# Score masks as 64 rows of the contraction, and Q and K of a batch in one tile that is held twice

## The chip, the cores and the metric

The kernel runs on one core of a Trainium2 chip. The time is device microseconds of one execution, the median of several. The core's engines are TensorE (PE in the profile; its weight loads are PEld), VectorE (DVE), ScalarE (ACT), GpSimd (POOL) and SyncE (SP), which here only issues transfers. Sixteen DMA engines move the data of the queues of SP and ACT.

## What is computed

Two transformer layers on x of 8 batches, 256 tokens, 128 features, in float32: a sliding-window attention (16 heads of 8 features), a convolution FFN with quantized weights, a linear attention without softmax (16 heads of 64), and a mixture of 16 experts. Only the first is touched:

```python
x = x + xattn0(layernorm(x), ctx)         # this case
x = x + ffn0(layernorm(x));  x = x + xattn1(layernorm(x), ctx);  x = x + moe(layernorm(x))

# xattn0, per head, in blocks of 64 queries; each block sees its own 64 keys and the 64 before them
scores = einsum('bhnrd,bhncd->bhnrc', q_blocks, k_two_blocks)
band   = (c >= r) & (c <= r + 64)          # r: query in its block, c: key among 128
valid  = band & ((block > 0) | (c >= 64))
attn   = softmax(where(valid, scores, min_float))
out    = einsum(attn, v_two_blocks)
```

## The kernel before

Everything stays in SBUF; a batch is a stage. The iteration of batch t runs three things at once: the attention of batch t (stage 1), FFN, linear attention and experts of batch t-1 (stage 2), and the projections and row scores of batch t+1. Each engine has its own program, written out by hand in the order in which its instructions run; semaphores (`have(engine, name, batch, step)`) tie them together. Iterations 0, 1, 7 and 8 are written out, and 2 to 6 are a hardware loop.

Scores in nearly float32 come from bf16 products. `proj` on ACT (L473) writes the high bf16 part of Q and K to `parts` and their full values to `qk`; POOL's `split_rem` (L403) makes the rest, ACT's `split_mid` (L479) the middle part, POOL's `split_low` (L407) the low part. `spread_parts` on SP (L271, L276) and `spread_mid` on ACT (L487) then copy the parts by DMA into Q and K, 8 partitions (one per feature) for each of six pairs of parts: 12 transfers of 64 KB, 48 contraction rows. Two more rows take minus the row maximum of each query (`spread_max`, L282).

The scores are made twice. `row_scores` (PE, eight steps, L702 and L707) has queries in the partitions; VectorE's `row_max` (L1141) reduces each step, `max_rows` (L714) turns the maxima, `max_parts` (L1148, L1150) splits them in two bf16 parts `nhl`. `key_scores` (PE, eight steps, L727 and L730) has the keys in the partitions and includes the two rows of the maximum; `exps` on ACT (L495) makes the exponentials from it, `values` (L749) multiplies them with V. In both, each PSUM bank begins with a product of the bf16 identity with a mask tile (`mask_s`, `mask_t`), onto which the score products add:

```python
pe.matmul(bank[:, :], identb[:, :], mask_t[:, min(n, 1):min(n, 1) + 1, :].broadcast_to([P, 8, WIN]),
          start=True, stop=False, skip_group_check=True)                       # L727
for h in range(8):
    last = pe.matmul(bank[:, WIN * h:WIN * h + WIN], K[:, 8 * half + h, WIN * n:WIN * n + KEYS],
                     Q[:, 8 * half + h, WIN * n:WIN * n + WIN], start=False, ...)   # L730
```

Around them in an iteration: DVE scales the FFN's input products to `hs` (L1203); ACT begins the convolution with `ffn_mid` (L514) and makes `ffn_tanh` in two halves (L521), between its exponentials; DVE finishes a half of `silu` after each (L1221); PE turns it (`ffn_turn`, L790); DVE takes the maxima (L1227), clips (L1230) and inverts, PE spreads the scale (`ffn_scale`, L797), ACT copies it (`q2b`, L527), DVE rounds (L1243, L1249), and PE multiplies by the second weight (`ffn_down`, L806).

At the start, VectorE's fills run in the order `fill_first`, `front(0)` (statistics of batch 0), `fill_masks`, `front_apply(0)` (normalizing batch 0, L1116), `fill_rest`. After the setup of the weights, `regroup` on SP (L300) copies two tiles of 8 partitions row by row, 16 transfers.

Of the kernel before, what the change touches and what calls it, by code (L numbers as in the profile page):

```python
# [16 lines left out]
BF16 = mybir.dt.bfloat16  # L17
# [4 lines left out]
P = 128  # L22
# [12 lines left out]
ROWS = len(COMBOS) * D0  # L35
# [22 lines left out]
COUNT = {"x_in": 16, "ctxT_in": 16, "ctx_in": 16, "qk_rows": 16 * 2 * len(COMBOS), "max_rows": 32, "out_st": 16,  # L58
# [15 lines left out]
def layers_kernel(nc, a, out):  # L74
    ctx = ExitStack()
    with ctx:
# [7 lines left out]
        loaded = {n: ctx.enter_context(nc.semaphore("ld_" + n)) for n in ("l0", "queries", "keys", "ffn", "l1", "sums", "moe")}  # L84
# [28 lines left out]
        w1, w2 = sb("w1_s", [P, HC * P]), sb("w2_s", [P, HC * P])  # L113
        w1q, w2q = sb("w1q", [P, HC * P], BF16), sb("w2q", [P, HC * P], BF16)
        wabs, wmean, wrec = sb("wabs", [P, 2]), sb("wmean", [P, 2]), sb("wrec", [P, 2])
        Wq, Wk, Wv, Wo = (sb(n, [P, C1, P]) for n in ("Wq_s", "Wk_s", "Wv_s", "Wo_s"))
# [4 lines left out]
        uflat, pflat = sb("uflat", [B, H1 * P]), sb("pflat", [B, H1 * P])  # L121
# [5 lines left out]
        mask_s = sb("mask_s", [P, T, KT], BF16)  # L127
        mask_t = sb("mask_t", [P, 2, WIN], BF16)
# [9 lines left out]
        ctx_all = sb("ctx_all", [P, B, S])  # L138
# [12 lines left out]
        mx = sb("mx", [P, H0, T])  # L151
        nhl = sb("nhl", [H0 * T, 2, P], BF16)
# [10 lines left out]
        hs = sb("hs", [P, HC, S + 2])  # L163
        hc = sb("hc", [P, HC, S])
        th = sb("th_s", [P, HC, S])
# [29 lines left out]
        inter = sb("inter", [P, MC, S])  # L195
# [30 lines left out]

        FILLS = ["mhalf", "eps", "pad", "ident", "identb", "K_empty", "mask_s", "mask_t", "K", "V", "denom", "ones",
                 "pick", "cparts"] + ["denom_own"] * HG
        CONSTS = ["ident", "identb"] + ["mask_s"] * 10 + ["mask_t"] * 3 + ["pick"] * PARTS
# [19 lines left out]
        def _(sp):  # L249
# [13 lines left out]
            def spread_parts(b):  # L263


                have(sp, "st_ps", b - 1)
                for part, made in enumerate(("qk_sb", "split_mid", "parts")):
                    have(sp, made, b, 0)
                    for c, (pq, _) in enumerate(COMBOS[:-1]):
                        if pq == part:  # L270
                            sp.dma_start(Q[D0 * c:D0 * c + D0, :, :], parts[:, pq, 0, :]).then_inc(sem["qk_rows"], 16)  # L271
                    if part == 0:
                        have(sp, "qk_sb", b, 1)
# [1347 lines left out]
```

## Time and profile before

| | |
|---|---|
| median of 3 runs | 480.87 us (477.0 to 481.67) |
| the profiled execution, its own time | 476.49 us |
| its span, first to last instruction | 474.8 us |
| mean granted clock of TensorE | 0.921 |
| busy of the span: PE / PEld / DVE / ACT / POOL | 84% / 61% / 70% / 37% / 24% |
| start of the kernel to the first row scores | 27.85 us |
| one middle iteration | 48.3 us |

The span is what the rows of the trace are timed in. The 1.7 us around it is the same for every version. A granted clock of 1.00 is TensorE's upper level, 2.4 GHz, and 0.50 its lower, 1.2 GHz.

### The profile page before, as it was taken

How to read it: one execution, taken by the hardware profiler on the slowest of the kernel's cores; microseconds unless marked ns; L12 is line 12 of the kernel's file. 1: busy time of each engine (PE TensorE's matmuls, PEld its weight loads, DVE VectorE, ACT ScalarE, POOL GpSimd, SP SyncE). 2: the span in 40 equal slices, each digit the busy share in tenths (PEclk: the TensorE clock that was granted, in tenths of full speed). 3: DMA queues.
4: the chain of work that ended last, by engine and by line, in shares of the span. 5: the costliest groups of instructions: out<-in, count | busy, mean ns of one | idle time of the engine just before them, and what ended most of it. 6: DMA issues, size and time to landing. Idle time of an engine off the chain costs nothing.

```text
span 474.8 us, 14063 instructions
## 1 busy us (share of the span) xinstructions
PE 396.5 (84%) x5356; PEld 291.3 (61%) x5356; DVE 334.5 (70%) x1122; ACT 174.5 (37%) x378; POOL 111.6 (24%) x182
## 2 busy tenths in 40 slices
PE   3277797798899889988998899889988998895577
PEld 2146461576587658765876577757775776485466
DVE  4935137677887788778877876789677967767463
ACT  1111340272338223823472337234633352433023
POOL 4600021012151215121522141224122401140204
PEclk9656799799999999999999989999999999978569
DMA  3750039106100510052005200440033000000000
GB/s 140 184 144 3 0 39 202 28 5 65 37 14 3 68 35 4 9 58 41 1 12 53 47 0 12 39 61 0 12 38 40 0 14 3 2 1 11 2 0 12
DMA packets 25251, 17.09 MB, mean 36 GB/s; under 512 B 2944, under 2 KB 23936, under 8 KB 25216
## 3 DMA queue, kind: packets, MB, share of 16 engines
q1 hardware_dynamic: 22176, 12.96, 16.3%
q10 hardware_dynamic: 3040, 3.67, 3.9%
q8 instruction: 22, 0.36, 0.3%
q14 instruction: 13, 0.11, 0.1%
HBM read 9.02 MB, written 1.05 MB: 21 GB/s over the span
## 4 chain that ended last, share of the span: by engine, by line
issue 33%; PE 27%; DVE 23%; POOL 9%; ACT 2%; SPq 2%; DMA 1%; DVEq 1%; POOLq 0%; ACTq 0%
POOL l_rs_s L392 4%; PE A L730 4%; PE A L727 4%; PE O L749 3%; DVE l_xn_s L1116 2%; DVE inter L1362 2%; DVE ga L1356 2%; SPq L300 2%; PE M L834 2%; DVE mx L1141 2%; POOL inter L421 1%; PE F L908 1%; POOL l_ve_s L389 1%; PE M L997 1%; PE F L876 1%
## 5 line engine op out<-in xcount | busy, mean ns | idle before, releaser
L421 POOL TENSOR_TENSOR inter<-inter,cbs 128x256 f32<-128x256 f32 x64 | 44.9, 729 | 102.3 <-ACT cbs L569 89.7
L389 POOL TENSOR_TENSOR l_ve_s<-l_mv_s,eps 128x2 f32<-128x2 f32 x32 | 6.3, 197 | 179.9 <-DVE l_mv_s L1111 179.9
L495 ACT ACTIVATE PT<-A 128x512 f32<-128x512 f32 x64 | 37.3, 595 | 18.8 <-PE A L730 17.3
L908 PE MATMUL F<-md_s,inter 128*128 128x128 f32 x288 | 42.6, 283 | 0.5 <-POOL inter L421 0.5
L1141 DVE TENSOR_REDUCE mx<-A 128x4 f32<-128x384 f32 x64 | 35.3, 552 | 9.8 <-PE A L707 9.4
L908 PEld LDWEIGHTS F<-md_s,inter 128*128 128x128 f32 x288 | 38.2, 194 | 4.5 <-POOL inter L421 2.2
L1116 DVE TENSOR_SCALAR l_xn_s<-x_s,l_mv_s,l_rs_s 128x128 f32<-128x128 f32 x64 | 25.0, 432 | 17.9 <-POOL l_rs_s L392 17.9
L834 PE MATMUL M<-PG,AT 128*128 128x128 f32 x256 | 36.8, 285 | 0.0
L561 ACT ACTIVATE gth<-M 128x256 f32<-128x256 f32 x48 | 18.4, 383 | 43.8 <-PE M L877 43.8
L702 PE MATMUL A<-mask_s,identb 128*128 128x384 bf16 x64 | 23.0, 360 | 12.7 <-DVE mx L1141 8.6
L876 PE MATMUL M<-x4T,mg_s 128*128 128x256 f32 x96 | 33.2, 429 | 0.2 <-DVE inter L1362 0.2
L834 PEld LDWEIGHTS M<-PG,AT 128*128 128x128 f32 x256 | 32.8, 198 | 0.5
L825 PE MATMUL F<-BV,G 128*128 128x512 f32 x64 | 31.3, 593 | 0.0
L877 PE MATMUL M<-x4T,mu_s 128*128 128x256 f32 x96 | 29.9, 395 | 0.0
L730 PEld LDWEIGHTS A<-Q,K 50*128 50x128 bf16 x512 | 18.7, 96 | 15.7 <-issue 15.7
L537 ACT ACTIVATE PG<-F 128x512 f32<-128x512 f32 x32 | 19.1, 598 | 25.1 <-PE F L825 25.1
L727 PE MATMUL A<-mask_t,identb 128*128 128x512 bf16 x64 | 25.4, 396 | 2.9 <-DMA Q<-nhl 2.7
L730 PE MATMUL A<-Q,K 50*128 50x64 bf16 x512 | 26.4, 193 | 0.0
L707 PEld LDWEIGHTS A<-K,Q 48*32 48x32 bf16 x1024 | 14.0, 97 | 17.5 <-issue 17.5
L707 PE MATMUL A<-K,Q 48*32 48x96 bf16 x1024 | 24.4, 218 | 0.0
L403 POOL TENSOR_TENSOR rem<-qk,parts_s 128x512 f32<-128x512 f32 x8 | 9.3, 1158 | 60.9 <-ACT qk L473 60.9
L392 POOL TENSOR_TENSOR l_rs_s<-l_ve_s,mhalf 128x2 f32<-128x2 f32 x32 | 22.3, 697 | 3.3 <-POOL l_ve_s L389 1.4
(241 smaller groups left out, 864.5 us busy)
## 6 DMA issues: line engine op xcount, KB each, us to landing
Q<-parts_s SPq DMA_DIRECT2D x40, 64.0 KB
K<-parts_s SPq DMA_DIRECT2D x40, 64.0 KB
x_s<-in_x SPq DMA_DIRECT2D x8, 128.0 KB, 2.2
ctxT_s<-in_ctxT SPq DMA_DIRECT2D x8, 128.0 KB, 2.2
ctx_all<-in_ctxT SPq DMA_DIRECT2D x1, 1024.0 KB, 9.3
ctxn<-in_ctx SPq DMA_DIRECT2D x8, 128.0 KB, 2.2
out<-y SPq DMA_DIRECT2D x8, 128.0 KB, 1.9
mg_s<-in_mg SPq DMA_DIRECT2D x1, 576.0 KB, 6.7
```

The lines of the kernel that those rows point to most:

```text
L392: pool.tensor_tensor(lrs[p][:, :], lve[p][:, :], mhalf[:, :], ALU.pow).then_inc(sem[p + "_rs"], 1)
L421: pool.tensor_tensor(inter[:, c, :], inter[:, c, :], cbs[:, c % 4, :], ALU.mult)\
L495: nc.scalar.activation(PT[:, n % 2, 8 * (k % 2):8 * (k % 2) + 8, :].rearrange("p h q -> p (h q)"), A[k % 2][:, :], ACT.Exp).then_inc(sem[" ...
L707: tile = pe.matmul(bank[QT * j:QT * j + QT, KT * h:KT * h + KT], Q[0:ROWS, HG * hg + h, q0:q0 + QT], K[0:ROWS, HG * hg + h, q0:q0 + KT], s ...
L727: pe.matmul(bank[:, :], identb[:, :], mask_t[:, min(n, 1):min(n, 1) + 1, :].broadcast_to([P, 8, WIN]), start=True, stop=False, skip_group_ ...
L730: last = pe.matmul(bank[:, WIN * h:WIN * h + WIN], K[:, 8 * half + h, WIN * n:WIN * n + KEYS], Q[:, 8 * half + h, WIN * n:WIN * n + WIN], ...
L825: pe.matmul(F[1 - k % 2][:, :], G[:, :], BV[:, 4 * k:4 * k + 4, :], start=True, stop=True)\
L834: pe.matmul(MB[0][:, 0:P], AT[:, h, :], PG[:, h, :], start=(h == 0), stop=False)
L876: pe.matmul(bank[:, 0:S], mg[:, c, :], x4T[:, :], start=True, stop=True)
L908: last = pe.matmul(Y[:, P * t:P * t + P], inter[:, c, P * t:P * t + P], md[:, c, :], start=(c == 0 and t == 0), stop=(c == MC - 1), skip_g ...
L1116: v.tensor_scalar(xn[p][:, t, :], src[:, t, :], lmv[p][:, t, 0:1], lrs[p][:, t:t + 1], ALU.subtract, ALU.mult).then_inc(sem[p + "_xn"], 1)
L1141: v.tensor_reduce(mx[:, HG * hg:HG * hg + HG, t], A[(k + 1) % 2][:, 0:HG * KT] .rearrange("p (h c) -> p h c", c=KT), AX.X, ALU.max).then_i ...
```

## The change

The mask products go. 64 more contraction rows take their place: the query side of these rows holds a 64x64 identity in each block of 64 queries (row r is 1 for query r), and the key side holds what is to be added to the score of query r and each key (0 or -1e30). The contraction becomes 64 mask rows, 48 part rows and 2 rows of the maximum, 114 in all (112 in `row_scores`).

A block's own keys and the keys before it need different masks, so the same key needs two sets of mask rows: the keys are held twice, one copy for even and one for odd blocks (`key_column` picks). Q and both copies of K are columns of one tile of 832 columns and 16 heads, and there are two such tiles, `QK[0]` and `QK[1]`, for even and odd batches. The mask rows are made once in `mrows` (5 selects on POOL) and copied to all 16 heads of both tiles by two transfers on SP, ahead of batch 0's parts. The parts of a batch are now 16 transfers, all on SP, one of them of 128 KB; they wait for the key scores of batch t-2 and no longer of t-1. ACT issues none.

Moved as well: `qk_proj` from after key-score step 3 to after step 1; ACT's `proj` from after the second tanh into two passes, before and after the first tanh; the loops take two batches per round. The maxima are turned as 16 partitions of 256 in place of 32 of 128. Several setup tiles share their space with tiles that are used later (`hs`, `hct`, `inter`), so ACT waits for `regroup` ahead of iteration 1, as VectorE did and does inside it.

```diff
+MROWS = WIN
+PROWS = MROWS + len(COMBOS) * D0
+KROWS = PROWS + 2
+KE = WIN
+QC = KE + S
+KO = QC + S
+QKC = KO + S
...
-        Q = sb("Q", [ROWS + 2, H0, S], BF16)
-        K = sb("K", [ROWS + 2, H0, WIN + S], BF16)
+        QK = [sb(f"QK{i}", [KROWS, H0, QKC], BF16) for i in range(2)]
...
+        def key_column(q0):
+            return q0 if q0 // WIN % 2 == 0 else KO - WIN + q0
...
-            def spread_parts(b):
+            def spread_parts(b, o):
-                have(sp, "st_ps", b - 1)
+                have(sp, "st_ps", b - 2)
+                have(sp, "qk_sb", b, 1)
+                for part, made in enumerate((None, "split_mid", "parts")):
+                    if made:
+                        have(sp, made, b)
+                    for c, (pq, pk) in enumerate(COMBOS):
+                        rows = slice(MROWS + D0 * c, MROWS + D0 * c + D0)
+                        if pq == part and pk == part:
+                            sp.dma_start(QK[o][rows, :, KE:KO], parts[:, part, :, :]).then_inc(sem["qk_rows"], 16)
+                        elif pq == part:
+                            sp.dma_start(QK[o][rows, :, QC:KO], parts[:, part, 1, :]).then_inc(sem["qk_rows"], 16)
+                        elif pk == part:
+                            sp.dma_start(QK[o][rows, :, KE:QC], parts[:, part, 0, :]).then_inc(sem["qk_rows"], 16)
                         if pk == part:
+                            sp.dma_start(QK[o][rows, :, KO:QKC], parts[:, part, 0, :]).then_inc(sem["qk_rows"], 16)
...
+            wait_made(sp, s_fill, FILLS, "QK")
+            wait_made(sp, s_const, CONSTS, "mrows")
+            for qk_ in QK:
+                sp.dma_start(qk_[0:MROWS, :, :], mrows[:, None, :].broadcast_to([MROWS, H0, QKC]))\
+                    .then_inc(loaded["masks"], 16)
...
                 if stage1:
                     exps(t, 0, 2)
+                if nxt:
+                    proj(t + 1, True)
                 if stage2:
                     ffn_tanh(t - 1, 0)
+                if nxt:
+                    proj(t + 1, False)
                 if stage1:
                     exps(t, 2, 4)
                 if stage2:
                     ffn_tanh(t - 1, 1)
-                if nxt:
-                    proj(t + 1)
...
             iteration(0, stage2=False)
+            act.wait_ge(s_rows, 16 * 2 * B)
             iteration(1)
...
-                pe.matmul(bank[:, :], identb[:, :], mask_t[:, min(n, 1):min(n, 1) + 1, :].broadcast_to([P, 8, WIN]),
-                          start=True, stop=False, skip_group_check=True)
+                k0, q0 = key_column(WIN * n), QC + WIN * n
                 for h in range(8):
-                    last = pe.matmul(bank[:, WIN * h:WIN * h + WIN], K[:, 8 * half + h, WIN * n:WIN * n + KEYS],
+                    last = pe.matmul(bank[:, WIN * h:WIN * h + WIN], QK[o][:, 8 * half + h, k0:k0 + KEYS],
+                                     QK[o][:, 8 * half + h, q0:q0 + WIN], start=True, stop=True, ...)
...
-                v.tensor_scalar(nhl[:, 0, :], A[1][0:H0 * T, 0:P], -1.0, None, ALU.mult).then_inc(sem["max_hi"], 1)
+                v.tensor_scalar(nhl[:, 0, :], A[1][0:H0, 0:S], -1.0, None, ALU.mult).then_inc(sem["max_hi"], 1)
...
             def fill_masks():
-                put("K_empty", K[:, :, 0:WIN], 0.0)
-                put("mask_s", mask_s[:, :, :], 0.0)
-                put("mask_t", mask_t[:, :, :], 0.0)
+                put("mrows", mrows[:, WIN:], 0.0)
+                put("mrows_pad", mrows[:, 0:WIN], MASKED)
+                for qk_ in QK:
+                    put("QK", qk_[MROWS:KROWS, :, 0:WIN], 0.0)
+                    put("QK", qk_[96:KROWS, :, WIN:], 1.0)
             def fill_rest():
-                put("K", K[32:ROWS + 2, :, WIN:], 1.0)
```

## Rows read from the trace of the kernel before

**Rows 1.** Busy time by stage: a middle iteration (length, PE, PEld, DVE, ACT, POOL, clock, DMA)

```profile
188.60:236.90 48.30, 44.22 (x658) 33.00 (x656) 38.15 (x132) 20.94 (x46) 12.91 (x21) 1.00 0.20 27
```

**Rows 2.** Chain that ended last, in that iteration: start, us, what

```profile
198.20 1.02 PE F L790 x8
...
201.57 0.66 PE F L797 x4
```

**Rows 3.** Timeline of PE, that iteration: start, us, instructions, [idle before]

```profile
190.92 0.38 PE L727 MATMUL A<-mask_t,identb 128*128 128x512 bf16 x1
191.23 0.40 PE L730 MATMUL A<-Q,K 50*128 50x64 bf16 x8
...
217.06 0.33 PE L702 MATMUL A<-mask_s,identb 128*128 128x384 bf16 x1
...
221.92 0.34 PE L702 MATMUL A<-mask_s,identb 128*128 128x384 bf16 x1 [1.69 <-DVE mx L1141]
```

**Rows 4.** Timeline of ACT, that iteration

```profile
192.77 1.06 ACT L495 ACTIVATE PT<-A 128x512 f32<-128x512 f32 x2
193.73 0.63 ACT L521 ACTIVATE th_s<-hc 128x512 f32<-128x512 f32 x1
194.25 1.18 ACT L495 ACTIVATE PT<-A 128x512 f32<-128x512 f32 x2
...
195.97 0.48 ACT L473 ACTIVATE parts_s<-M,bqs 128x256 bf16<-128x256 f32 x1
196.34 0.47 ACT L473 ACTIVATE parts_s<-M,columns_s 128x256 bf16<-128x256 f32 x1
```

**Rows 5.** Timeline of DVE, that iteration

```profile
195.98 0.69 DVE L1221 SCALAR_TENSOR_TENSOR hc<-th_s,hc 128x512 f32<-128x512 f32 x1 [0.47 <-ACT th_s L521]
198.82 1.29 DVE L1227 TENSOR_REDUCE am<-F 128x1 f32<-128x512 f32 x2 [2.15 <-PE F L790]
200.14 0.56 DVE L1230 TENSOR_SCALAR cl<-am 128x2 f32<-128x2 f32 x1
...
235.07 0.28 DVE L1148 TENSOR_SCALAR nhl<-A 32x128 bf16<-32x128 f32 x1 [0.40 <-PE A L714]
```

**Rows 6.** Timeline of POOL, that iteration

```profile
199.52 1.16 POOL L407 TENSOR_TENSOR parts_s<-rem,parts_s 128x512 bf16<-128x512 f32 x1 [0.74 <-ACT parts_s L479]
```

**Rows 7.** Timeline of all engines, start of the kernel

```profile
6.21 0.48 DVE L1378 MEMSET K<- 50x512 uint32 x1
...
7.32 0.61 DVE L1116 TENSOR_SCALAR l_xn_s<-x_s,l_mv_s,l_rs_s 128x128 f32<-128x128 f32 x2 [0.45 <-POOL l_rs_s L392]
...
8.84 3.47 DVE L1378 MEMSET K<- 18x4096 bf16 x1 [0.91 <-issue]
...
12.76 2.17 SPq L271 DMA_DIRECT2D Q<-parts_s  x3
...
27.85 0.10 PEld L702 LDWEIGHTS A<-mask_s,identb 128*128 128x128 bf16 x1 [2.54 <-issue]
```

**Rows 8.** Stages again, last two columns DMA share and GB/s: spreads, then weights

```profile
203.00:215.00 12.00, 10.16 (x137) 7.18 (x125) 8.67 (x32) 2.84 (x6) 2.88 (x7) 1.00 0.63 64
80.00:83.00 3.00, 2.11 (x38) 0.64 (x35) 2.01 (x4) 0.00 (x0) 0.00 (x0) 1.00 0.87 344
```

**Rows 9.** DMA queue of ACT, the page's third part: packets, MB, share

```profile
q10 hardware_dynamic: 3040, 3.67, 3.9%
```

**Rows 10.** Timeline of SP and DVE around the start of iteration 1

```profile
81.65 5.60 SPq L300 DMA_DIRECT2D urow<-uflat  x8
...
93.58 1.21 DVE L1479 TENSOR_TENSOR prow<-prow,brow_n 16x1024 f32<-16x1024 f32 x1 [0.51 <-DMA prow<-pflat]
```

**Rows 11.** Row scores of batch 0 end (PE), and row maxima of batch 1 (DVE)

```profile
35.57 0.39 PE L714 MATMUL A<-ident,mx 128*32 128x128 f32 x1 [0.66 <-DVE mx L1141]
...
82.35 1.11 DVE L1141 TENSOR_REDUCE mx<-A 128x4 f32<-128x384 f32 x2 [0.73 <-PE A L707]
```

**Rows 12.** Timeline of PE in iteration 7, where no projection follows

```profile
391.56 1.09 PE L790 MATMUL F<-ident,hc 128*128 128x128 f32 x8
```

More of the change, by code:

```diff
@@ L83, in layers_kernel @@
         sem = {n: ctx.enter_context(nc.semaphore(n)) for n in COUNT}
-        loaded = {n: ctx.enter_context(nc.semaphore("ld_" + n)) for n in ("l0", "queries", "keys", "ffn", "l1", "sums", "moe")}
+        loaded = {n: ctx.enter_context(nc.semaphore("ld_" + n)) for n in ("l0", "masks", "queries", "keys", "ffn", "l1", "sums", "moe")}
         s_fill = ctx.enter_context(nc.semaphore("s_fill"))
@@ new lines, in make_masks @@
+                wait_made(pool, s_fill, FILLS, "mrows")
+                odd_upper = mrows[:, KO:QKC].rearrange("p (n c) -> p n c", c=WIN)[:, 1:NB:2, :]
+                for m_ in (blocks(KE, 2, 2), odd_upper):
+                    step(pool.affine_select(out=m_, in_=m_, compare_op=ALU.is_ge, fill=MASKED, base=0,
+                                            pattern=[[0, 2], [-1, WIN]], channel_multiplier=1))
+                for m_ in (blocks(KE + WIN, 1, 1), blocks(KO, 2, 2)):
+                    n = m_.shape[1]
+                    step(pool.affine_select(out=m_, in_=m_, compare_op=ALU.is_ge, fill=MASKED, base=0,
+                                            pattern=[[0, n], [1, WIN]], channel_multiplier=-1))
@@ L377, in make_pick @@
+                m_ = blocks(QC, NB, 1)
+                step(pool.affine_select(out=m_, in_=m_, compare_op=ALU.not_equal, fill=1.0, base=0,
+                                        pattern=[[0, NB], [-1, WIN]], channel_multiplier=1))
             def make_pick():
@@ L465, in front, with proj @@
                 nc.scalar.activation(xnT[:, :], proj_bank(b)[:, 0:S], ACT.Copy).then_inc(sem["xnT_sb"], 1)
-            def proj(b):
+            def proj(b, *passes):
                 have(act, "qk_ps", b)
                 have(act, "qk_rows", b - 1)
-                for high in (True, False):
-                    for i, (bias, scale) in enumerate(((bqs[:, :], SCALE0), (bk, 1.0))):
+                for high in passes:
+                    for i, (bias, scale) in enumerate(((bk, 1.0), (bqs[:, :], SCALE0))):
                         nc.scalar.activation(parts[:, 0, i, :] if high else qk[:, i, :],
-                                             proj_bank(b)[:, S * i:S * i + S],
+                                             proj_bank(b)[:, S * (1 - i):S * (1 - i) + S],
                                              ACT.Identity, bias=bias, scale=scale).then_inc(sem["qk_sb"], 1)
@@ L647, in _ @@
             front(0)
-            proj(0)
+            proj(0, True, False)
             load(act, "ffn", FFN_LOADS)
@@ L686, in qk_proj, with row_scores @@
                 pe.matmul(bank[:, S:2 * S], wk, ctxT[:, WIN:], start=True, stop=True).then_inc(sem["qk_ps"], 1)
-            def row_scores(b, first, last):
+            def row_scores(b, o, first, last):
                 if first == 0:
@@ L713, in max_rows, with key_scores @@
                 have(pe, "rowmax", b)
-                pe.transpose(A[1][0:H0 * T, 0:P], mx[:, :, :].rearrange("p h t -> p (h t)"), ident[:, :])\
-                    .then_inc(sem["maxT_ps"], 1)
-            def key_scores(b, k):
+                for t in range(T):
+                    last = pe.transpose(A[1][0:H0, P * t:P * t + P], mx[:, t, :], ident[:, :])
+                last.then_inc(sem["maxT_ps"], 1)
+            def key_scores(b, o, k):
                 n, half = k // 2, k % 2
@@ L1453, in setup_weights @@
                 dve.wait_ge(s_setv, setv[0])
+                step(v.memset(hs[:, :, 0:1], 0.0))
+                step(v.memset(hs[:, :, S + 1:S + 2], 0.0))
                 for d_, b_ in ((bkd, bk1), (bvd, bv1)):
```

169 lines of the change are left out of this document (66 added, 103 removed).

## The prediction

> **What bounds the kernel now.** I read the stages first, then the chain of waits, then each engine's timeline in one middle iteration. The stage view says that PE is busy 44.2 of 48.3 us, the next engine 38.2 [rows 1]. That points to PE, and the change takes work from PE alone, so the reader's first guess would be that all of it comes off. The chain refines it. From the first key-score mask at 190.92 us to the scale's product at 201.57 it runs through PE, mask products included [rows 2, 3]. After that it leaves PE: ACT's copy, DVE's rounding, then normalizations over DVE and POOL. In the second half of the iteration PE waits for VectorE, 1.69 us in front of a row-score step [rows 3]. So 8 masks of key scores lie on the path and 8 masks of row scores mostly do not. The start of the kernel is a stage of its own: it takes 27.85 us to the first row scores, and the 2.54 us ahead of them are a wait that no engine ends, so one for DMAs [rows 7].
>
> **What goes.** A key-score mask holds PE from 190.92 to 191.23, 0.31 us [rows 3]. A row-score mask takes at most its own 0.33 us [rows 3]. That is 8 x 0.31 + 8 x 0.33 = 5.1 us of PE in an iteration. The score products get 112 or 114 rows in place of 48 or 50; the mask product with all 128 rows loads its weights in the 0.10 us [rows 7], and no row shows more rows costing more, so I take 0. No row shows a 64-column product with over 64 rows. If it paced like the mask's own 0.31 us for 512 columns it would be no slower than the 0.40 us of eight products now [rows 3]; if it were half as slow again, a step would cost 0.2 us more. Most of that would fall in PE's new idle time.
>
> **The middle iterations, key scores.** What is late next is ACT, because half of `proj` comes in front of the tanh and half in front of exponentials 2 and 3. ACT's starts give prices: two exponentials 0.96 (192.77 to 193.73), a tanh 0.52 (to 194.25), one projection pass of a half 0.37 [rows 4]. The new order from 192.77 is: two exponentials 193.73, two projections 194.47, tanh 194.99, two projections 195.73, two exponentials 196.69, second tanh, done at 197.3. Today the projections come after the second tanh, and that tanh lets DVE's last `silu` run from 195.98 to 196.67 [rows 5], 1.5 us before PE comes to `ffn_turn` at 198.20 [rows 2]. Then `silu` ends at 197.3 + 0.7 = 198.0, and `ffn_turn` starts at 198.05. Six of eight masks, 1.9 us, have by then turned into PE idle time, and the gain is 0.1.
>
> Behind `ffn_turn` come key-score steps 6 and 7 (two masks, 0.62), then the scale's product, which also waits for DVE: maxima 1.29, then a clip that takes 0.56 for two elements and ends at 200.70, just after POOL's low part ends at 200.68 [rows 5, 6]. It waited for POOL. The earlier projection moves POOL's step 0.6 us earlier, so the clip no longer waits. Both sides of that product come 0.6 to 0.7 earlier. From there the chain is serial and keeps it.
>
> **The middle iterations, the rest.** Row scores: PE waits for DVE before step 2 [rows 3] and the last maximum is DVE's turn at once, so the masks give 0.1. `max_rows` is two turns in place of one, +0.1. `max_parts` reads 256 columns in place of 128, on DVE ahead of the next batch's statistics and on the path: 0.28 each for two instructions [rows 5], so between 0 and 0.56 more; I take 0.27. Sum: -0.65 - 0.1 + 0.1 + 0.27 = -0.4, rounded up to -0.5 with the 0.1 of `ffn_turn`. For iterations 2 to 6 this is -2.5 us. The bounds are +0.5 (product slower, parts 0.56) and -2.5 an iteration (all eight key-score masks, as if ACT were not in the way).
>
> DMA traffic: the parts are 18 units of 64 KB in place of 12. Alone on the queues 12 units move in 12.2 us, 64 GB/s [rows 8], so 18 take 18.3. Today they start at 203 because SP waits for the last key score. With two tiles they start at 195.5 and land at 214, before their reader, the row scores at 217.06 [rows 3]: no cost, cover 3 us. Behind them on SP stand the loads of x and ctx, which wait for POOL's residual, far behind. ACT loses two issues in a gap: 0.
>
> **Iterations 0, 1 and 7.** In 0 there is no FFN on ACT, so all 8 masks come off: 8 x 0.31, some of it at the lower clock: -2.8. In 7 no projection stands in front of ACT's second tanh, so of the six masks ahead of `ffn_turn` at 391.56 [rows 12] the four that feed the tanh come off, some 1.4, and 0.6 of the two behind: -2. In 1, ACT waits for `regroup` before it does anything. Those 16 transfers are issued from 81.65 on, and VectorE passes the same wait at 93.58 [rows 10]; today ACT has by then copied the FFN's input and DVE has made `hs`. Now these 2.5 us come after the wait, and what batch 1's row scores gain ahead of it is lost in it: +2.5.
>
> **The start.** Here the change adds most. (a) `fill_masks` stands ahead of `front_apply(0)` on VectorE. It now fills rows 96 to 113 of both tiles with 1.0, each 18 x (16 x 768) = 12288 elements. The 4096 elements of K take 3.47 us [rows 7], so each takes 10.4. With two zero fills of 0.48 [rows 7] and 0.5 for `mrows`, the fills end at 6.2 + 22.3 = 28.5. Batch 0 is normalized there and not at 7.32 [rows 7]: +21.2. The fill of K that it replaces came behind that point and hid under DMAs. (b) Only then may SP issue the two mask transfers, 64 x 16 x 1664 bytes each, 3.41 MB, and batch 0's parts queue behind them. ACT's queue, with 1.2 KB packets the nearest in size, moved 3.67 MB in 3.9% of 16 engines' 474.8 us, 18.5 us [rows 9], 198 GB/s: 17.2 us. The bounds are 9.9 us at 344 GB/s, the weight loads [rows 8], and 53 us at the 64 GB/s of the spreads [rows 8]; as those write 8 partitions and this 64, half of that, 26 us, is my upper end for the range. They land at 28.5 + 1.3 + 17.2 = 47. (c) The parts, ready at 12.7 + 21.2 = 33.9, follow. Today from their first issue at 12.76 to PE at 27.85 they take 15.1 us beside the weight loads [rows 7]; 18 units take 18.3 alone to 22.6 beside them. With 19, PE starts the row scores at 66 in place of 27.85: +38. With the fast masks and nothing beside: 39.7 + 18.3 = 58, +30. With the slow ones: 56 + 22.6 = 78.6, +51. (d) The row scores then take 0.58 a step by VectorE in place of 7.7 for eight [rows 11], -2 after waits. VectorE's weight setup is behind them as before; the 1 MB of ctx, queued behind the parts, lands some 5 us before its reduction.
>
> The Trainium skill, SBUF — State Buffer, Door 1: The DMA port swizzle, says that 64 partitions reach no more ports than 32, with an asymptote of 218 GB/s: the masks would take 15.6 us. The same section gives a port 27.2 GB/s, and 8 neighbouring partitions two ports, so 54 GB/s for the spreads; the measured 64 GB/s is above it, and the measurement decides. By the page's figure the 18 units would take 21.7 us, 3 more. No run here shows the masks' rate yet.
>
> **Sum.** Start +38 - 2, iteration 0 -2.8, iteration 1 +2.5, iterations 2 to 6 -2.5, iteration 7 -2: +31. The profiled execution took 476.5, so 507.7; it was 4.4 below the median of the runs, and I forecast the median, 480.9 + 31 = 512.
>
> **Rivals.** First, PE's whole time comes off: 5.1 us in each of iterations 2 to 7 and the rest as above, -30.6 - 2 - 2.8 + 2.5 + 30 = -2.9, 478, no change, with the start at its fast end. For it speaks the chain through PE [rows 2], against it the ACT order just worked out and DVE's turn in the second half. Chance 0.05. Second, faster: the mechanism is the start hiding. If the fills ran at half the elements, as the zero fills packed in words do, they would end at 17.6; with masks at 344 GB/s the parts land at 17.6 + 1.3 + 9.9 + 18.3 = 47, +19, and with all of PE's time off the kernel takes 467. It decides below a fill of about 5 us a tile. Against it: the row for the same value and type is 3.47 us for 4096. Chance 0.04. Third, the masks move at the spreads' rate, 53 us: the start is +74, 548. For it: spreads are the only copies from SBUF to SBUF here; against it: they touch few partitions. Chance 0.08. Fourth, the parts do not queue behind the masks but move beside them: ready at 33.9, they land some 21 later at 55, start +27, 501; inside the range. Chance 0.15. My forecast keeps 0.68.
>
> **Chances and range.** 1% (4.8 us) is about what a measurement of this kernel can tell from no change. Low end: start +30 - 2, iterations 2 to 6 at -2.5, -12.5, others -2.3: 494; high end: start +51, iterations +0.5: 532. The range 495 to 531 leaves out the first three rivals. Faster 0.04, same 0.05, slower 0.91.
>
> **What would show it.** Two fills of about 10.4 us on DVE before the first L1116 at 28.5; first row scores at 66 (58 to 79); mask transfers landing at 47; PE idle before `ffn_turn` of 1.5 to 2 us, released by DVE's `silu` after ACT's tanh; the clip at 0.17 us; middle iterations of 47.8. If middle iterations are below 46, ACT was not next; if the first L1116 comes before 20, the fills were mispriced.

## The result: 10% slower, and the profile after

The changed kernel takes 531.68 us, median of 4 runs (527.65 to 537.61), the kernel before on the same chip 481.27 (477.0 to 482.2); the ratio is 1.104, 95% interval 1.094 to 1.114. The forecast of 512 had the sign right and the size wrong: the median is 0.7 us above the range of 495 to 531. The profiled execution is the longest of the four, 537.61 us with a span of 535.9, against 476.49 and 474.8 before. Every kernel here has some executions that are one to three per cent longer than its others; medians are of all of them, the ratios leave the long ones out.

To see where the 61 us lie, take one instruction that comes once in an iteration, the first V projection (L678 before, L683 after). Its second occurrence is at 66.25 us before and 108.55 after, +42.3. The six intervals that follow take 288.8 before and 308.6 after, +19.7. The rest is the same within a microsecond. So two thirds is the start, a third is iterations that should have become shorter.

The start, timeline of all engines (start, us, instructions, [idle before]); compare [rows 7]:

```profile
6.40 0.48 DVE L1383 MEMSET QK<- 50x512 uint32 x1 [0.16 <-issue]
9.50 10.30 DVE L1383 MEMSET QK<- 18x12288 bf16 x1 [2.62 <-issue]
...
23.06 10.30 DVE L1383 MEMSET QK<- 18x12288 bf16 x1 [2.62 <-issue]
33.39 1.43 SPq L311 DMA_DIRECT2D QK<-mrows  x2
33.40 0.60 DVE L1121 TENSOR_SCALAR l_xn_s<-x_s,l_mv_s,l_rs_s 128x128 f32<-128x128 f32 x2
...
42.35 5.19 SPq L288 DMA_DIRECT2D QK<-parts_s  x1
...
75.35 0.83 PE L711 MATMUL A<-QK 112*32 112x96 bf16 x32 [29.48 <-issue]
...
80.52 0.59 PE L720 MATMUL A<-ident,mx 128*16 128x128 f32 x2 [0.67 <-DVE mx L1146]
```

A fill costs more than its own row: the 2.62 us of idle "issue" in front of it belong to it, 12.9 us for 12288 elements. The kernel before shows the same if one looks for it: 0.91 and 3.47 for 4096 [rows 7], 1.07 ns an element. The two mask transfers are issued at 33.39 and 34.16 us. The view of their tile has one line for both:

```profile
DMA to landing us min/median/max: 11.6/17.8/24.0
```

So the first tile's masks land at 45.0 us and the second's at 58.2, and the row scores wait for both. The stages of their traffic and of the parts', last two columns DMA share and GB/s:

```profile
36.00:45.00 9.00, 4.91 (x36) 4.51 (x36) 6.60 (x25) 1.56 (x4) 1.16 (x1) 0.76 0.90 184
57.00:69.00 12.00, 0.00 (x0) 0.00 (x0) 0.00 (x0) 0.00 (x0) 0.00 (x0) 0.50 0.62 79
```

At 184 GB/s alone the masks would have taken 18.5 us. But from 45.9 us on, the weights that ACT's queue loads move beside them. The queues from 33.0 to 56.9 us:

```profile
q1 hardware_dynamic: 2128, 3.46, 66.9%
q10 hardware_dynamic: 576, 1.57, 22.6%
```

Middle iterations, the timeline of PE in two pieces; compare [rows 2, 3]:

```profile
243.11 0.89 PE L735 MATMUL A<-QK 114*128 114x64 bf16 x16 [1.03 <-ACT PT L503]
244.91 1.53 PE L794 MATMUL F<-ident,hct 128*128 128x128 f32 x8 [0.91 <-DVE hct L1226]
246.37 1.08 PE L753 MATMUL O<-PT,V 128*32 128x64 f32 x32
...
250.50 0.51 PE L753 MATMUL M<-PT,V 128*32 128x64 f32 x21
255.36 0.41 PE L753 MATMUL M<-PT,V 128*32 128x64 f32 x11 [4.36 <-issue]
255.71 1.03 PE L810 MATMUL F<-w2q,int 128*128 128x128 bf16 x8
...
291.47 0.28 PE L770 MATMUL F<-identb,int 128*128 128x128 bf16 x2 [3.02 <-issue]
...
294.53 0.63 PE L735 MATMUL A<-QK 114*128 114x64 bf16 x16
```

Three things are to be seen. The masks have turned into idle time in front of `ffn_turn`, 1.03 and 0.91 us, released by ACT and by DVE. Behind it TensorE is at its lower clock for a while: `ffn_turn` takes 1.53 us in place of 1.09 [rows 12], and the granted clock from 246 to 250 us is 0.65. And there is a kind of row that the kernel before doesn't have: 4.36 us of idle "issue" in the midst of 32 equal products that wait for nothing, and 3.02 at the first instruction after the loop's jump back. I call these stops. There are four behind the first row scores, 1.53, 4.36, 3.02 and 3.77, together 12.7 us. In the page's third part the queue that brings instructions has doubled:

```profile
q8 instruction: 22, 0.36, 0.3%
q8 instruction: 43, 0.70, 0.6%
```

The first line is the kernel before, the second the changed kernel. The trace has the time of each of these packets, 16 KB apiece, and narrow windows find them. This is the queue within the stop of 4.36 us, from 251.00 to 255.36:

```profile
q8 instruction: 1, 0.02, 2.7%
```

The packet starts at 251.80, after TensorE has run dry, and takes 1.89 us (2.7% of 16 engines' 4.36 us); TensorE goes on 1.67 us after its end. The other three stops are alike: TensorE goes on 1.68, 1.80 and 1.88 us after the end of an instruction packet.

The stages, length, PE busy, ..., granted clock; a middle iteration before is 48.3 at 1.00 [rows 1]:

```profile
157.01:206.11 49.10, 41.91 (x642) 32.99 (x641) 38.31 (x132) 20.12 (x46) 12.87 (x20) 0.97 0.32 40
206.11:260.77 54.66, 44.71 (x642) 35.18 (x641) 38.14 (x132) 20.23 (x46) 12.86 (x20) 0.91 0.30 37
260.77:312.11 51.34, 41.50 (x642) 32.57 (x641) 38.23 (x133) 20.22 (x46) 12.85 (x20) 0.97 0.21 29
```

The last item is iteration 1, timelines of ACT and PE; compare [rows 10]:

```profile
135.85 0.42 ACT L509 ACTIVATE x1k_s<-x_s 128x256 f32<-128x256 f32 x1 [21.73 <-DMA prow<-hct]
```

```profile
136.59 1.04 PE L785 MATMUL F<-q1T,w1q 128*128 128x256 bf16 x4 [5.16 <-ACT q1T L512]
```

PE waits 5.16 us for ACT, ACT for `regroup`. From the turn of batch 1's maxima (L720, before L714) to `ffn_turn` it is 18.1 us, before 13.5.

### The profile page after: what moved, and what is told of

Its sections match the earlier page's. It is cut to its first block, busy times and chain, and to the rows that moved or that the text cites. A ratio compares the mean times of both kernels' runs of the same rounds, so it can differ in the third digit from the quotient of the medians.

```text
span 535.9 us, 13724 instructions
## 1 busy us (share of the span) xinstructions
PE 375.2 (70%) x5236; PEld 291.5 (54%) x5236; DVE 351.8 (66%) x1124; ACT 167.9 (31%) x378; POOL 108.6 (20%) x174
## 3 DMA queue, kind: packets, MB, share of 16 engines
q10 hardware_dynamic: 864, 2.62, 1.5%
HBM read 9.02 MB, written 1.05 MB: 19 GB/s over the span
## 4 chain that ended last, share of the span: by engine, by line
issue 37%; DVE 22%; PE 19%; ACT 8%; POOL 8%; SPq 2%; ACTq 1%; DVEq 1%; DMA 1%; POOLq 0%
DVE QK L1383 4%; POOL l_rs_s L408 4%; ACT PT L503 2%; DVE l_xn_s L1121 2%; PE O L753 2%; PE F L912 2%; DVE ga L1361 2%; DVE inter L1367 2%; SPq L319 2%; PE F L880 1%; DVE mx L1146 1%; PE F L794 1%; PE F L881 1%; POOL inter L437 1%; ACT hct L522 1%
## 5 line engine op out<-in xcount | busy, mean ns | idle before, releaser
L711 PE MATMUL A<-QK 112*32 112x96 bf16 x1024 | 25.2, 230 | 43.6 <-issue 29.5
L711 PEld LDWEIGHTS A<-QK 112*32 112x32 bf16 x1024 | 15.1, 105 | 61.1 <-issue 36.4
L503 ACT ACTIVATE PT<-A 128x512 f32<-128x512 f32 x64 | 34.9, 608 | 20.1 <-PE A L735 20.1
L838 PE MATMUL M<-PG,AT 128*128 128x128 f32 x256 | 38.0, 292 | 0.0
L1121 DVE TENSOR_SCALAR l_xn_s<-x_s,l_mv_s,l_rs_s 128x128 f32<-128x128 f32 x64 | 25.0, 431 | 17.5 <-POOL l_rs_s L408 17.3
L838 PEld LDWEIGHTS M<-PG,AT 128*128 128x128 f32 x256 | 35.4, 209 | 0.5
L735 PE MATMUL A<-QK 114*128 114x64 bf16 x512 | 23.9, 199 | 7.7 <-ACT PT L503 6.6
L735 PEld LDWEIGHTS A<-QK 114*128 114x128 bf16 x512 | 19.5, 101 | 12.9 <-ACT PT L503 11.2
L1383 DVE MEMSET QK<- 50x512 uint32 (+1 forms) x4 | 21.6, 5392 | 5.6 <-issue 5.6
```

Of the source, the lines that this page charges most:

```text
L503: nc.scalar.activation(PT[:, n % 2, 8 * (k % 2):8 * (k % 2) + 8, :].rearrange("p h q -> p (h q)"), A[k % 2][:, :], ACT.Exp).then_inc(sem[" ...
L711: tile = pe.matmul(bank[QT * j:QT * j + QT, KT * h:KT * h + KT], QK[o][0:PROWS, HG * hg + h, QC + q0:QC + q0 + QT], QK[o][0:PROWS, HG * hg ...
L735: last = pe.matmul(bank[:, WIN * h:WIN * h + WIN], QK[o][:, 8 * half + h, k0:k0 + KEYS], QK[o][:, 8 * half + h, q0:q0 + WIN], start=True, ...
L838: pe.matmul(MB[0][:, 0:P], AT[:, h, :], PG[:, h, :], start=(h == 0), stop=False)
L1121: v.tensor_scalar(xn[p][:, t, :], src[:, t, :], lmv[p][:, t, 0:1], lrs[p][:, t:t + 1], ALU.subtract, ALU.mult).then_inc(sem[p + "_xn"], 1)
L1383: v.memset(ap, value).then_inc(s_fill, 1)
```

## Experiments

My theory after the result: the start is mis-priced fills plus slow parts; in the iterations ACT is next (as predicted), the clock falls in the new idle time, and TensorE stops for instructions. Rivals: the reordering is itself the loss, or the part traffic is.

**First group** (kernel before on that chip: 479.07, 7 runs).

a_again: the changed kernel with no edit.

> The changed kernel itself, once more, for a profile to compare the next three with. 528 to 533 us. In the first profile PE stood still three times in the middle or at the head of a batch with nothing that the profile names (4.4, 3.8 and 3.0 us). If they come from the program's layout, they are at the same instructions again; if from chance, they are elsewhere or gone.

Measured: 540.05 (533.88 to 548.13), ratio 1.127 (1.116 to 1.139). The stops are at the same instructions, 1.50, 4.40, 2.69 and 4.10 us, so they belong to the program. The time does not repeat as well: on the first chip the same kernel had a ratio of 1.104, and 528 to 533 us were expected here. So a few us between kernels on different chips say nothing by themselves.

b_loop2: the kernel before, TensorE's and SyncE's loops of two batches.

```diff
-            with pe.Fori(2, B - 1) as t:
-                iteration(t)
+            with pe.Fori(1, B // 2 - 1) as i:
+                iteration(i * 2)
+                iteration(i * 2 + 1)
+            iteration(B - 2)
```

> The kernel before with nothing changed but the loops of PE and SP, which take two batches per round (PE writes out iteration 6 too). Theory loop: PE's stops come from fetching a longer loop body; then this kernel has them and is 3 to 12 us slower than before. Rival, traffic: they come from the larger part transfers in flight while PE's instructions are fetched; then this kernel is within 2 us of before, with no stop over 1 us.

Measured: 482.21, ratio 1.011 (1.004 to 1.017). PE's timeline:

```profile
242.58 0.28 PE L767 MATMUL F<-identb,int 128*128 128x128 bf16 x2 [4.00 <-issue]
```

One stop of 4.00 at the jump back, none in the midst of a stage, and 3.1 us more in the median, the low end of the theory. The jump back of a longer loop explains the one kind; the other needs something more. The queues from 190 to 380 us show what the longer loop does, first the kernel before, then b_loop2:

```profile
q1 hardware_dynamic: 9058, 4.46, 17.5%
q10 hardware_dynamic: 1088, 0.52, 2.8%
q14 instruction: 1, 0.01, 0.0%
```

```profile
q1 hardware_dynamic: 9248, 4.52, 17.5%
q10 hardware_dynamic: 1088, 0.52, 2.7%
q8 instruction: 23, 0.38, 0.9%
```

With one batch in TensorE's loop no instruction packet comes for 190 us. With two, they come in every iteration.

c_packed: the two large fills as 32-bit words, half the elements.

```diff
-                    put("QK", qk_[96:KROWS, :, WIN:], 1.0)
+                    put("QK", qk_[96:KROWS, :, WIN:].bitcast(F32), ONES2)
```

> The changed kernel with the two fills of 1.0 written as 32-bit words, 6144 elements in place of 12288. Theory: each fill costs 1.05 us per 1000 elements, and everything at the start hangs on it, so 12.9 us less: 518. The recorded duration alone (0.84 per 1000) would give 10.3. Rival: the DMAs are the bound at the start and the fill hides; less than 3 us.

Measured: 528.27, ratio 1.107 (1.100 to 1.115), 11.8 below a_again. Timeline of DVE:

```profile
8.49 5.18 DVE L1384 MEMSET QK<- 18x6144 f32 x1 [1.34 <-issue]
```

6.5 us in place of 12.9, twice, and the first row scores 10.6 us earlier: the fills are on the path, for most of the 12.8 us, and go by elements, 1.06 us a thousand in 32-bit words and 1.05 in bf16. (The Trainium skill, VectorE: DVE Perf Modes, Zero memsets can be issued as uint32 (trn2), says a memset takes one cycle per element whatever its type, and speaks of zeros. The trace agrees on the first, and shows that a pair of 1.0 packs as well.)

d_mask2late: masks of tile 1 issued behind batch 0's parts, with a semaphore of their own (`load_masks(QK[1], "masks2")` after the parts).

> The changed kernel with the second tile's mask transfer issued behind batch 0's parts and the later loads, and a wait for it ahead of batch 1's row scores. Theory: batch 0's parts queue behind both mask transfers, so one transfer less ahead of them gives 8.5 to 9 us: 522. Rival: the engines are shared with the weight loads and the parts anyway and the total is what counts; 0 to 4 us.

Measured: 534.42, ratio 1.119 (1.110 to 1.127), 5.6 below a_again; first row scores 4.6 earlier. That is between the theory's 8.5 to 9 and the rival's 0 to 4, so both hold in part: the first tile's masks land at 48.5 us, but the parts then take 20.9 us to the row scores, beside the weight loads, and 17.2 in the changed kernel.

**Second group** (before: 482.59, 13 runs).

e_projlate: `qk_proj` back behind key-score step 3, ACT's `proj` back behind the second tanh.

> The changed kernel with ACT's projection behind the second tanh, in one piece, and the projection's product behind key-score step 3, both as before. Theory ACT: the early projection makes ACT late and PE idle 0.9 to 1.0 us in front of exponentials and of the FFN's turn, and the clock falls to 0.5 for some 2 us after it; then the idle time and the falls go and 1 to 2 us an iteration come back, 5 to 12 us below the changed kernel. Rival: the iteration hangs on DVE and POOL in any case; within 3 us.

Measured: 534.36, ratio 1.110 (1.097 to 1.124), 5.7 below a_again, but that ran on another chip, and the changed kernel's own first ratio was 1.104. So no gain is shown. PE's timeline:

```profile
324.67 0.51 PE L709 MATMUL A<-QK 112*32 112x96 bf16 x16 [4.33 <-DMA QK<-parts_s]
```

Now PE waits 4.3 to 5.0 us for parts in front of the row scores of four iterations. The 18 units need the early order. The stops in mid-stage shrink to 1.55 and 1.68 us, the one at the jump back stays, 3.33.

f_mask8: the kernel before with its 16 mask products cut to 8 columns; the scores are then unmasked.

```diff
-                pe.matmul(bank[:, :], identb[:, :], mask_t[:, min(n, 1):min(n, 1) + 1, :].broadcast_to([P, 8, WIN]),
-                          start=True, stop=False, skip_group_check=True)
+                pe.matmul(bank[:, 0:8], identb[:, :], mask_t[:, 0, 0:8], start=True, stop=True, skip_group_check=True)
```

> The kernel before with each mask product cut to 8 of its 384 or 512 columns, each score product starting its own columns; scores stay unmasked, which leaves out the band and the empty block. It prices what the mask products cost where nothing else is changed. By the prediction's steps, with the projection late as before, PE gains until the FFN's silu ends and again behind it: 1.5 to 2 us an iteration, 10 to 14 us in all, 466. Rival PE-bound: 0.2 us for each of 128 products, 25 us, 454. Rival nothing on the path: 479.

Measured: 486.49, ratio 1.006 (0.999 to 1.014): nothing is gained by taking most of the mask time off TensorE and changing nothing else. The expectation of 466, by the prediction's own steps, missed by 20 us. PE's timeline, then stages:

```profile
173.85 0.18 PE L702 MATMUL A<-mask_s,identb 128*128 128x8 bf16 x1 [2.01 <-DVE mx L1141]
...
176.48 0.31 PE L884 MATMUL M<-identb,cparts 128*96 128x128 bf16 x2 [0.82 <-DVE cparts L1348]
...
179.84 1.22 PE L876 MATMUL M<-x4T,mg_s 128*128 128x256 f32 x2
```

```profile
172.96:176.96 4.00, 2.28 (x41) 1.75 (x42) 3.67 (x20) 0.43 (x2) 0.00 (x0) 0.96 0.01 2
176.96:182.96 6.00, 6.00 (x35) 4.40 (x35) 4.09 (x14) 1.70 (x4) 2.78 (x4) 0.50 0.00 0
```

The saved products turn into idle time in front of DVE's maxima, and after it TensorE runs 6 us at 0.50. A pair of products takes 1.22 us there, 0.70 at full clock. The five middle intervals take 247.8 us at a mean clock of 0.93, in the kernel before 242.5 at 0.99.

g_partslate: parts wait for the key scores of batch t-1, as before.

> The changed kernel with the parts waiting for the key scores of batch t-1, as before. Theory traffic: PE's stops of 4 us in the middle of the value products come from instruction fetch behind the parts' packets; with the parts later, they go or move behind other work, 4 to 9 us less. Against it: 18 units take 18 us from 202 of an iteration on and would now land after the first row score wants them, 2 to 4 us more in each of six iterations; sum 3 to 15 us more than the changed kernel. Rival: stops are the loop's alone and stay where they are.

Measured: 565.64, ratio 1.168 (1.148 to 1.189), far more than the 3 to 15 us expected. PE waits 5.1 to 7.6 us for parts in each middle iteration, and the iterations take 54.7 to 56.5. There is no stop in mid-stage in it: in one iteration the first part is issued at 322.0 us and the 96 products in which the changed kernel stops run from 322.5 to 324.0. Starting parts an iteration's key scores earlier, which is what the second tile allows, is thus worth some 25 us or more (a_again, on another chip, took 540.05).

h_head: e_projlate with a short start: masks of tile 0 copied as soon as `mrows` is made, tile 1's behind the parts, and the fills behind `front_apply(0)`, packed, in the columns of K alone.

> The late projection (e_projlate) and a shorter start: mask rows are copied as soon as they are made, the first tile's ahead of the parts and the second's behind them; the fills of the tiles come after batch 0's normalization, in packed words and for the keys' columns only. Theory: the start's cost is the fills ahead of the normalization and the queue behind both masks; the first row scores at 36 to 42 in place of 74, 32 to 38 us less than e_projlate: about 495. Rival: the setup has other waits behind it, 15 to 25 less.

Measured: 502.16, ratio 1.045 (1.032 to 1.058), 32 below e_projlate. First row scores at 44.46 us, 32 earlier. So 32 of some 52 us of loss were the order of the start and the size of its fills. The absolute figures, 36 to 42 and 495, were missed.

**Third group** (before: 480.90, 11 runs), all with the short start.

i_early: h_head with the changed kernel's early projection, except that on TensorE the four steps of `mix` stand ahead of `qk_proj` and not behind it; so it is in all kernels below.

> The short start of the kernel before this one (masks of the first tile ahead, the second tile's behind the parts, fills behind the first normalization), but with the changed kernel's own orders: qk_proj after key-score step 1 and ACT's proj around its first tanh. Theory: the early order does what it is for, since the row scores no longer wait 4 us for parts, and pays the same back in the idle time in front of ffn_turn, in the clock after it and in two stops of TensorE; so the time is 502, the same as with the late order, within 4 us. Rival 1: the early order is a loss of its own, and the time is 510 or more. Rival 2: the early order is worth the whole 4 us of an iteration, and the time is 480.

Measured: 503.14 (496.28 to 512.21), ratio 1.044 (1.037 to 1.052). The first theory's number, on another chip than h_head: no gain of the early order is left. What takes it is argued from the stages, and not told apart by this run.

j_fill: i_early and ahead of each score step a product that is thrown away.

```diff
+                pe.matmul(bank[:, 0:512], identb[:, :], identb[:, None, :].broadcast_to([P, 4, P]),
+                          start=True, stop=True, skip_group_check=True)
```

> The kernel i_early with one product more ahead of each of the 16 score steps: the identity times 512 (key scores) or 384 (row scores) columns into the same bank, thrown away by the score products that follow, so as long as the masks that the change removed, 5 us of TensorE in an iteration. It computes the same. Theory that TensorE's clock takes the gain: the granted clock of the middle iterations goes from 0.93 to 1.00, and although TensorE has 5 us more to do in each, they get shorter by 1 to 2 us, the kernel by 5 to 10 us. Rival, the gain is not there because ACT and VectorE are next, and the clock follows from that without costing anything: the same time within 1%. Rival, work on TensorE costs its time: up to 30 us slower.

Measured: 505.97, ratio 1.056 (1.050 to 1.062). Stages:

```profile
179.10:227.68 48.58, 42.90 (x659) 32.83 (x657) 38.12 (x132) 20.36 (x46) 12.90 (x20) 1.00 0.29 40
227.68:287.50 59.82, 47.02 (x658) 36.60 (x657) 38.19 (x132) 20.35 (x46) 12.89 (x20) 0.91 0.27 35
```

Half of my theory. Four of five middle iterations are 48.2 to 48.7 at clock 1.00, as in the kernel before, although 16 products were added. Without stops the five take 244.5 us; in i_early it is 251.5 at a mean clock of 0.92, but in an execution of 510.45. But the stops, 4.34 and 4.83 us, now meet in one iteration of 59.8, and the total is no better.

k_actwait: i_early with ACT's wait for `regroup` moved ahead of `ffn_mid`.

```diff
-            act.wait_ge(s_rows, 16 * 2 * B)
-            iteration(1)
+            iteration(1, rows=True)     # waits between front and ffn_mid
```

> The kernel i_early with ACT's wait for regroup in iteration 1 moved behind its copies of q1 and of the FFN's input, ahead of ffn_mid, the first that writes to a shared tile. Theory: TensorE's wait of 5.2 us for q1 in iteration 1 goes, and 3 to 5 us of it are kept. Rival: VectorE passes the same wait a little later, so the time is the same and TensorE waits at the first ffn_turn instead.

Measured: 494.78, ratio 1.032 (1.026 to 1.037), 8.4 below i_early. The wait of PE goes. What it is worth the stage shows better than the median, as executions of i_early differ by 16 us: batch 1's interval takes 49.2 us in place of 51.6, 2.4 less, a little under the 3 to 5 expected.

l_both: both edits.

> Both edits of the two kernels above. Theory: they add up, 8 to 14 us below i_early, near 490, still above the kernel before, because the start is 17 us longer and TensorE has its stops. Rival: only one of them is worth anything.

Measured: 500.17, ratio 1.038 (1.032 to 1.045), 3 below i_early and 5 above k_actwait: they do not add up. Against j_fill the wait gives 5.8; the products cost 5.4 against k_actwait.

**Fourth group** (before: 477.16, 7 runs), to settle the stops.

m_unroll: l_both with the two loops written out.

> The kernel l_both with the loops of TensorE and SyncE written out, so that TensorE's program runs straight on and never jumps back. Two stops of TensorE that nothing names are left in l_both, 3.9 us at the loop's back edge and 4.7 us in the middle of a stage. Theory that they are fetches of instructions: the one at the back edge goes; the one in the middle of a stage, where parts are on the DMA queues, stays or comes more often. Time 3 to 4 us below l_both if it stays single. Rival: both stops belong to the place in the work (data), so both stay.

Measured: 496.37, ratio 1.035 (1.021 to 1.048), 3.8 below l_both, but on another chip and at nearly the same ratio, so the gain is not shown. The stops are: none over half a microsecond from iteration 1 on, though instruction packets keep coming (19 from 190 to 380 us). The stages are like this one, the last of the five 49.6 at 0.97:

```profile
181.54:229.94 48.40, 42.94 (x659) 32.82 (x657) 38.13 (x132) 20.36 (x46) 12.85 (x20) 1.00 0.29 37
```

n_lessparts: l_both, the second copy of the keys' parts cut to one head from batch 2 on (odd blocks then see old keys).

> The kernel l_both, loops as there, with the second copy of the keys' parts (for odd blocks) cut to one head of 16 from batch 2 on, so the parts of a batch are about 12 units of 64 KB in place of 18, and odd blocks of the later batches are scored with old keys (left out on purpose of the traffic). Theory that the stop in the middle of a stage is a fetch behind the parts on the DMA queues: it falls from 4.7 us to under 2.5 or goes, while the 3.9 us at the back edge stay; 2 to 4 us less in all. Rival: the longer loop alone makes it, and it stays at 4.7 us.

Measured: 500.57, ratio 1.046 (1.036 to 1.057). PE's timeline:

```profile
258.40 0.39 PE L781 MATMUL F<-identb,int 128*128 128x128 bf16 x2 [4.03 <-issue]
...
278.22 0.22 PE L764 MATMUL M<-PT,denom 128*32 128x64 f32 x1 [2.05 <-issue]
```

At the same instruction l_both stops for 4.66 us. With a third less traffic in parts it is 2.05, and the jump back is unchanged. The instruction packet takes as long in both, 1.7 us, but here it starts 1.24 us before TensorE stops and in l_both 1.19 us after. In time nothing is gained (the 2 to 4 us expected did not show).

**Fifth group** (before: 479.58, 11 runs), the products' own price without loops.

o_nofill: m_unroll without the thrown-away products, so the whole change with a short start and no loop.

> The kernel m_unroll (short start, ACT's wait moved, loops written out) without the thrown-away products: so 5 us less for TensorE in an iteration, and no fetch stops to blur it. Theory that idle time in front of ffn_turn and the clock that falls after it take the gain: middle iterations of 48 to 51 us at a granted clock of 0.93 to 1.00, and a total within 1% of the kernel with the products, which is 496. Rival, the products do cost something and taking them away is a gain of its own: 485 or less. Rival, the clock takes more than the gain: 504 or more.

Measured: 488.88 (483.03 to 499.04), ratio 1.015 (1.006 to 1.022), the best version, still slower than the kernel before. It is below the theory's 491 and above the rival's 485, so neither is met. PE's timeline, and the stage of the second stop:

```profile
167.04 0.52 PE L759 MATMUL M<-PT,denom 128*32 128x64 f32 x18 [2.67 <-issue]
...
314.29 1.01 PE L816 MATMUL F<-w2q,int 128*128 128x128 bf16 x8 [4.93 <-issue]
```

```profile
309.00:314.00 5.00, 0.36 (x28) 0.19 (x16) 1.46 (x4) 0.00 (x0) 0.00 (x0) 1.00 0.62 63
```

The stops are back, in straight code: no jump is needed, and with 16 products less an iteration they fall into other places, again while parts move (DMA share 0.62).

p_unroll2: m_unroll once more.

> The kernel m_unroll once more, on the same chip as o_nofill, as its partner: 496 within 1%, middle iterations at a granted clock of 1.00 and 48.1 to 48.9 us, no stop of TensorE from iteration 1 on.

Measured: a median of 500.47, with executions of 489.76 and 492.40, and four of 499.75 to 502.04 at about the same granted clock (0.89 to 0.92). Its profile (492.4) has four of five stages as expected, the last is 49.6 at 0.97; two stops of 1.1 us lie in its iteration 0. What the four near 500 spend 10 us on, no profile shows.

The two profiles of o and p (488.0 and 492.4) give the price of the 16 products; it is a pair of single executions. To the second V projection it is 73.36 us without and 80.52 with them, -7.2; 1.7 of it is that parts landed earlier and 1.1 a stop in p, which leaves -4.4. The five middle intervals take 248.7 and 243.3; without o's two stops, 7.6, it is 241.1 and -2.2. The rest, from the last V projection on, is 117.0 and 119.3, -2.3.

## Why the prediction was right, and where it failed

Stretch by stretch, on the spans of the two profiled executions (V projection: the first of each iteration, as above):

| stretch | forecast | measured |
|---|---|---|
| start to the first row scores | +38 | +47.5 |
| from there to the second V projection (row scores, iteration 0) | -4.8 | -5.2, with a stop of 1.5 in it |
| the next interval (iteration 1) | +2.5 | +2.1 |
| the five middle intervals (iterations 2 to 6) | -2.5 | +17.6 |
| the rest | -2 | -0.9 |
| sum | +31 | +61.1 |

**The step that failed: the term "iterations 2 to 6 -2.5" of the "Sum".** The five intervals took 17.6 us more instead. The term had nothing for what the change does to TensorE's own program, which stops for instructions: at the jump back of a loop of two batches (b_loop2: 4.0 us), and in the midst of a stage (4.66 us in l_both, 2.05 with less traffic in n_lessparts; none in g_partslate, where parts come later). That is 11.2 of the 17.6. The other 6.4, 1.3 an interval, go with the granted clock, whose price was in no term either: 0.87 to 0.97, falling behind the new idle time and behind the stops (the 8 products of L810 behind the 4.36 take 1.03 us, 0.64 in the kernel before). In kernels with the same iterations the five intervals without their stops take 248.9 us at a mean clock of 0.93, 249.8 at 0.93 (a_again), 246.7 at 0.94 (c_packed) and 244.9 at 0.95 (d_mask2late), before 242.5 at 0.99. So the 6.4 are not fixed, and that the clock is all of them is argued.

**What bounds the iterations: right in kind.** ACT came next. PE's new idle time up to `ffn_turn` is 1.03 (behind ACT's exponentials) + 0.91 (behind DVE's `silu`) = 1.9, forecast 1.5 to 2, and the clip takes 0.17 as forecast. By o and p the masks are worth -2.2 in the five intervals and -2.3 at the end, forecast -2.5 and -2, and -4.4 in the row scores of batch 0 and iteration 0, forecast -4.8. Without its stops, o_nofill's five intervals take 241.1 against 242.5 before, -0.3 each, forecast -0.5. But f_mask8, where nothing else is changed, gained nothing: the clock of what follows fell.

**Fills (a): mis-sized.** 10.4 us each was the row's own time; with the idle time in front it is 12.9. The first L1121 came at 33.40 and not at 28.5, +4.9. c_packed confirms the price.

**Masks (b): mis-sized.** The rate alone was near, 184 GB/s for 198. But the prediction put the weight loads beside the parts, and 1.57 MB of them moved beside the masks. The second tile's masks landed at 58.2 and not at 47, +11.2, of which 4.9 are the late fills and 6.3 its own. The rival that they move at the spreads' 64 GB/s is out.

**Parts (c): near.** From the masks' landing to the first row scores it is 17.2 us, forecast 19. Together the row scores started at 75.35, forecast 66: 4.9 + 6.3 - 1.8 = 9.4 of the missing microseconds. The rival that parts move beside the masks is not borne out: they were issued from 38.68 on and landed behind them.

**Iteration 1: right in sum.** PE waits 5.16 us for ACT, which puts `ffn_turn` 4.6 us later, and 2.5 of that come off elsewhere. k_actwait gets 2.4 us back although the tiles stay shared.

**The range.** Its high end of 532 leaves out the -2 of the row scores; with it the same sum gives 530. That the median lies only 0.7 us above 531 is luck: the profiled execution was to be 507.7 and took 537.6, and without the 11.2 us of stops that the sum lacks the median would have been inside.

What is shown: the fills, the queue of masks and parts, ACT's wait, the stop at the jump back, and that less traffic shortens the other one. That the stops are fetches of instructions is shown as far as a trace can. In all profiles there are 41 stops of 1.4 us or more outside the first row scores of a batch; in each, TensorE goes on 1.5 to 2.4 us after the end of an instruction packet. The packets of those in mid-stage take 1.7 to 2.0 us, where the median of all packets is 1.1. A trace does not name the engine that a packet is for. Open: what decides where a stop falls, since more than a dozen packets as slow have none behind them and m_unroll has none with the same traffic as o_nofill; how much the clock alone costs; and what p_unroll2's four executions near 500 spend their 10 us on.

## To carry to other kernels

Price a fill by the distance from the instruction before to the one behind, not by its row, and keep what the first batch doesn't read behind the first batch: 32 of some 52 us here were the start. A transfer's price is when the last of its group lands, with what moves beside it, not a median. Work taken off an engine is worth what the next engine leaves, and here less, as TensorE's clock fell behind the new idle time; cut the products to nothing in the old kernel first (f_mask8), which shows it in one run. When a change lengthens a loop or adds traffic beside it, look in the trace for idle "issue" in the midst of equal products, and for an instruction packet in it.

## What the runs showed of the hardware

- Stops of TensorE without a releaser, up to 5.2 us (d_mask2late), at a fixed instruction of each program, each ending 1.5 to 2.4 us behind an instruction packet: at a loop's jump back (2.7 to 4.3 us in all 13 kernels with a loop of two batches, in neither of the two with a loop of one) or in the midst of straight code while parts move. The Trainium skill, Runtime: NRT & Kernel Launch, Instruction fetch mechanics, says that a taken branch out of the fetched pages forces a fetch, which the jump back agrees with, and that fetches along straight code are mostly hidden; 4.93 us in o_nofill, without a loop, with an instruction packet inside, are not hidden.
- A loop of one batch on TensorE (kernel before, 658 products and their weight loads) runs from 190 to 380 us without an instruction packet; with two batches (b_loop2) it is 23 packets of 16 KB.
- Behind 2.01 and 0.82 us of idle time TensorE's granted clock was 0.50 for 6 us (f_mask8). Behind 1.69 and 0.50 us at the same instructions it stayed at 1.00 (kernel before, 173 to 185 us).
- With 3.4 MB of masks on the queues, the issue of one transfer took up to 5.19 us on SP, and 2.62 and 2.48 us on ACT; ACT's next instruction (`split_mid`) came after 6.65 us without work. In g_partslate, with the queues empty, a part's issue took 0.71 us.
- Score products with 114 contraction rows are no slower than with 50: 16 of them take 0.63 us at 294.53, 8 took 0.40 before [rows 3].
